# Where VectorE and ScalarE take up a row's end: places from a forecast, a combination without transposes, and own terms two rows at a time

### What does this kernel compute?

```python
def cheb(x, L, weight):                    # K = 4
    terms = [x, L @ x]
    for _ in range(2, 4):
        terms.append(2.0 * (L @ terms[-1]) - terms[-2])
    return einsum("kni,kio->no", stack(terms), weight)
...
def sage(X, adj, W, b):
    deg = clip(sum(adj, axis=1) + 1.0, 1.0)
    h = (adj @ X + X) / deg
    out = relu(concatenate([X, h], axis=1) @ W + b)
    return out / maximum(norm(out, axis=1), 1e-12)
...
x = x + cheb(relu(layernorm(x)), adj, w_cheb)
x = x + sage(relu(layernorm(x)), adj, W, b)
```

### Which lines change?

1. **Places from a forecast.** The host planner now forecasts when each strip is turned (`turned`) and each unit done (`unit_done`), from fixed prices. VectorE turns strips ahead of a row's epilogue as long as they are forecast to be turned by the time of the combination (plus up to 8 us of slack where the vector is needed late), their place in the ring is free by then, and the buffers of sums allow it. By these formulas the epilogue comes after the second to fourth strip of the next row in sweep 1 (later than before in rows 0 to 3 and 5 to 15), after the first or second in the short rows of sweep 2, after the third or fourth in the long ones, in sweep 3 up to the sixth strip of what follows, and mostly after the third or fourth in the final rows of sweep 4. Both halves of the epilogue now follow each other directly.
2. **ScalarE's sums.** Before the copy of a row it sums the strips forecast to be turned up to 6 us after the row's end (none to five of what follows); the rest of those that the epilogue's place needs come after the copy, before the root. There are four buffers of sums instead of two.
3. **Combination without transposes.** The weights for `sum_p` get an identity as further columns (192 columns in sweep 1, 128 in sweep 2), so that what was transposed comes out of the same product. `ps_lin` and `ps_tr` become `ps_out`, two banks.
4. **Joined rows.** Where a row has at most two single blocks and begins and ends with a pair, the singles go into one half of `ps_pair`; it then has no `ps_single`, no `sum_s`, and no product with it. These are rows (1,14), (2,13) to (2,0), (3,4), (3,6), (3,8), (3,12), (3,13).
5. **Own terms in two rows at once.** Row C < 8 of sweep 1 transposes the vectors of C and C + 8, one into each half of the partitions (the second by an ordinary product with the identity), and one product per chunk makes both own terms in `ps_own`; VectorE adds both to `res` at once. Rows 8 to 15 have none.

```diff
+        alone = [J for _, J0, w in pieces for J in range(J0, J0 + w) if self.kind(J) == SINGLE]
+        self.joined = self.has_pair and 0 < len(alone) <= JOINED * H and \
+            self.kind(self.units[0][1][0]) == PAIR == self.kind(self.units[-1][1][-1])
+        self.has_single = SINGLE in kinds and not self.joined
...
+    for u, (n, i, Js) in enumerate(units):
+        while len(turned) <= i:
+            k = len(turned)
+            w = strips[k][3]
+            freed = unit_done[free_at[k] - 1] if free_at[k] else 0.0
+            queue[narrow[k]] = max(queue[narrow[k]], freed) + (NARROW_LOAD if narrow[k] else GH * max(1.25, 0.165 * w))
+            turning = max(turning, queue[narrow[k]] + LANDING) + 0.15 * steps_of[k] + 1.07 * w
+            turned.append(turning)
+        begin = max(unit_done[-1] if unit_done else 0.0, turned[i])
+        begin += COMBINE * sum(at == u for at in epilogue_at)
+        unit_done.append(begin + cost_to[u + 1] - cost_to[u])
...
+        combined_at = unit_done[at - 1] + COMBINE
+        spare = min(8.0, max(0.0, (unit_done[need - 1] if need > at else combined_at) - combined_at - CHAIN[rows[n].sweep]))
+        ahead = strip_at[at - 1]
+        while ahead + 1 < len(strips) and free_at[ahead + 1] <= row_start[n + 1] and may_sum(ahead + 1, n) and \
+                turned[ahead + 1] <= combined_at + SLACK + spare:
+            ahead += 1
+        end_strip.append(ahead)
+        ahead = first_strip[n + 1]
+        while ahead <= end_strip[n] and turned[ahead] <= unit_done[row_start[n + 1] - 1] + AHEAD and may_sum(ahead, n) and \
+                free_at[ahead] <= row_start[n + 1]:
+            ahead += 1
+        sum_strip.append(ahead)
...
-                ahead = first_strip[n + 1]
-                if n + 1 < len(rows) and free_at[ahead] + 2 < row_start[n + 1]:
-                    ahead += 1
-                sum_rows(ahead)
+                sum_rows(sum_strip[n])
...
                 last.then_inc(s_evac, 1)
+                sum_rows(end_strip[n] + 1)
                 if n in root_rows:
-                    sum_rows(steps_to.index(end_step[n]))
...
-                    nc.vector.tensor_tensor(x1, x1, lin, ALU.add)
+                    then(nc.vector.tensor_tensor(x1, x1, lin, ALU.add))
+                    if C < OWN:
+                        own = res[:].rearrange("p (k m c) f -> p k m c f", k=2, c=CB)[:, :, C, :, :]
+                        nc.vector.tensor_tensor(own, own, ps_own[:].rearrange("p c k f -> p k c f"), ALU.add)
...
-                    if ended < begun and step > end_step[ended]:
-                        epilogue_end(ended)
-                        ended += 1
...
+                    while finished < len(rows) and step >= end_step[finished]:
+                        epilogue(finished)
+                        if finished in root_rows:
+                            epilogue_end(finished)
+                        finished += 1
...
                     if row.sweep == 1:
-                        nc.tensor.matmul(both, S, rhs_s1[:], start=True, stop=False)
+                        if row.C < OWN:
+                            nc.tensor.matmul(ps_own[:, c, :, :], XT, rhs_x1[:], start=True, stop=True)
                         if row.has_pair:
-                            nc.tensor.matmul(lin, PR, rhs_p1[:], start=False, stop=False)
-                        last = nc.tensor.matmul(lin, XT[0:F, :], rhs_x1[:], start=False, stop=True)
+                            last = nc.tensor.matmul(whole, PR, rhs_p1[:], start=True, stop=not row.has_single)
+                        if row.has_single:
+                            last = nc.tensor.matmul(both, S, rhs_s1[:], start=not row.has_pair, stop=True)
...
-                if row.sweep in (1, 2) and row.has_pair:
-                    for c in range(CB):
-                        last = nc.tensor.transpose(ps_tr[:, c, :, :], sum_p[:, P * c:P * c + P], ident[:])
...
+                            elif row.joined:
+                                side = F if row.sweep == 2 else 0
+                                last = nc.tensor.matmul(ps_pair[n % 2][side:side + F, cells],
+                                                        vec[:, CB * J + c, single_slot, :], moving,
+                                                        start=False, stop=False)
+                                single += 1
```

More of the change, by code:

```diff
@@ L190, in cheb_sage_kernel @@
     sum_strips = [i for i, (n, _, _, _) in enumerate(strips) if rows[n].summed(i - first_strip[n])]
-    x_rows = [n for n, r in enumerate(rows) if r.sweep == 1 or r.sweep == 4 and r.final]
+    x_rows = [n for n, r in enumerate(rows) if r.sweep == 1 and r.C < OWN or r.sweep == 4 and r.final]
     root_rows = [n for n, r in enumerate(rows) if r.sweep >= 3 and r.final]
@@ L239, in cheb_sage_kernel, with may_sum @@
     extra_rows = [n for n, r in enumerate(rows) if r.sweep > 1 and sums_of(n)]
+    def may_sum(i, n):
+        r = strips[i][0]
+        return r not in extra_rows or extra_rows.index(r) < SUMS or extra_rows[extra_rows.index(r) - SUMS] < n
+    turned, unit_done, queue, turning = [], [], [0.0, 0.0], 0.0
+    for u, (n, i, Js) in enumerate(units):
[9 more added lines that the diff above has]
+        unit_done.append(begin + cost_to[u + 1] - cost_to[u])
+    end_strip, sum_strip = [], []
+    for n, at in enumerate(epilogue_at):
+        if n + 1 == len(rows):
+            end_strip.append(len(strips) - 1)
+            sum_strip.append(len(strips))
+            continue
+        need = first_need.get(n, n_units)
+        combined_at = unit_done[at - 1] + COMBINE
[10 more added lines that the diff above has]
+        sum_strip.append(ahead)
+    end_step = [steps_to[i + 1] for i in end_strip]
     adj_v = adj.rearrange("(a c r) m -> a r c m", a=Q, r=32)
@@ L433, in sum_rows @@
                     lo, hi = row.summed(i - first_strip[n])
[L434 to L436 removed]
+                    if row.sweep > 1 and extra_rows.index(n) >= SUMS:
+                        act.wait_ge(s_degsum, extra_rows.index(n) - SUMS + 1)
+                    into = row_sums[:, row.C, :] if row.sweep == 1 else more_sums[:, extra_rows.index(n) % SUMS, :]
                     for p in range(steps_of[i]):
@@ L454, in _ @@
                         act.wait_ge(s_lin, x_rows[x_rows.index(n) - 1] + 1)
-                    nc.scalar.activation(vec_t[0:F, :], ps_xt[0:F, :], ACT.Copy).then_inc(s_xtc, 1)
+                    kept = slice(0, P if row.sweep == 1 else F)
+                    nc.scalar.activation(vec_t[kept, :], ps_xt[kept, :], ACT.Copy).then_inc(s_xtc, 1)
                 act.wait_ge(s_unit, row_start[n + 1])
@@ L540, in epilogue @@
                 sl = slice(CB * C, CB * C + CB)
-                x1, pt = res[:, sl, :], part[:, sl, :]
-                lin, new, tr = ps_lin[:, :, 0, :], ps_lin[:, :, 1, :], ps_tr
+                x1, pt = by_bank(res[:, sl, :]), by_bank(part[:, sl, :])
+                scratch = by_bank(tmp[:])
+                lin, new, partial = combination(0), combination(1), combination(2)
                 if row.sweep == 4 and row.final and C == 0:
@@ L578, in epilogue @@
                     else:
-                        last = nc.vector.memset(pt, 0.0)
+                        last = nc.vector.memset(part[:, sl, :], 0.0)
                     last.then_inc(s_read, 1)
-                    then(centre(vec[:, sl, 1, :], x1, sl, CB))
+                    then(centre(vec[:, sl, 1, :], res[:, sl, :], sl, CB))
                     then(nc.vector.tensor_tensor(tmp[:], vec[:, sl, 1, :], vec[:, sl, 1, :], ALU.mult))
@@ L655, in transpose_vector @@
                     pe.wait_ge(s_xtc, xts[0])
-                src_slot = 0 if row.sweep == 1 else 1
-                for c in range(CB):
-                    last = nc.tensor.transpose(ps_xt[0:F, P * c:P * c + P], vec[:, CB * row.C + c, src_slot, :], ident[:])
+                first = row.sweep == 1
+                for k, C in enumerate((row.C, row.C + OWN) if first else (row.C,)):
+                    for c in range(CB):
+                        chunk = vec[:, CB * C + c, 0 if first else 1, :]
+                        if k:
+                            last = nc.tensor.matmul(ps_xt[F:P, P * c:P * c + P], chunk, ident[:], start=True, stop=True)
+                        else:
+                            last = nc.tensor.transpose(ps_xt[0:F, P * c:P * c + P], chunk, ident[:])
                 last.then_inc(s_xt, 1)
```

115 lines of the change are left out of this document (55 added, 60 removed).

### What did one profiled run look like?

One profiled execution on the slowest core, in us unless ns is written; L12 is line 12 of the kernel. 1 busy time (PEld: TensorE's weight loads), 2 busy tenths in 40 slices (PEclk: granted clock), 3 DMA queues, 4 the chain that ended last, 5 costly groups with the idle time before them and its releaser, 6 DMA issues.

```text
span 2428.2 us, 29911 instructions
## 1 busy us (share of the span) xinstructions
PE 2102.4 (87%) x12104; PEld 1645.5 (68%) x12104; DVE 1661.0 (68%) x1260; ACT 688.3 (28%) x1667; POOL 1345.5 (55%) x1437
## 2 busy tenths in 40 slices
PE   2888899999999989999999867787888999977776
PEld 1555567788888867878888655566777777845554
DVE  7876877577776447666766454764666768588787
ACT  2444341543433146212123443511112221200010
POOL 5766655556555256357665252525574756667761
PEclk9999999999999989999999988888999999988898
DMA  9999999989998769689988777658896999999995
GB/s 277 366 368 357 348 355 348 324 297 349 319 309 304 228 172 296 234 297 302 318 273 305 213 220 236 203 179 290 263 278 221 362 322 339 305 365 317 298 262 154
DMA packets 225099, 702.67 MB, mean 289 GB/s; under 512 B 48834, under 2 KB 79554, under 8 KB 224962
## 3 DMA queue, kind: packets, MB, share of 16 engines
q0 software_dynamic: 168192, 664.89, 81.0%
q1 hardware_dynamic: 51776, 34.64, 5.6%
q10 hardware_dynamic: 4994, 1.25, 0.4%
HBM read 698.55 MB, written 2.10 MB: 289 GB/s over the span
## 4 chain that ended last, share of the span: by engine, by line
PE 74%; DVE 16%; issue 4%; ACT 3%; DMA 2%; POOL 2%; SPq 0%; DVEq 0%; ACTq 0%
PE ps_pair L736 52%; PE ps_single L742 15%; DVE ring L621 11%; POOL ring L392 2%; ACT ring L441 2%; DMA ring<-in_adj_dram,index 1%; PE ps_lin L700 1%; PE ps_lin L699 1%; PE ps_lin L690 1%; PE ps_lin L695 1%; PE ps_lin L684 1%; PE ps_lin L687 1%; PE ps_tr L703 1%; PE ps_lin L696 1%; ACT sum_s L460 0%
## 5 line engine op out<-in xcount | busy, mean ns | idle before, releaser
L392 POOL DMA_INDIRECT ring<-in_adj_dram,index x1424 | 1344.0, 944 | 1029.3 <-issue 402.8
L621 DVE STREAM_TRANSPOSE ring<-ring 128x2048 f32<-128x2048 f32 (+7 forms) x742 | 1479.3, 2053 | 164.9 <-ACT ring L441 141.2
L736 PE MATMUL ps_pair<-ring,vec 128*128 128x256 f32 x5760 | 1316.1, 389 | 104.4 <-DVE ring L621 79.2
L736 PEld LDWEIGHTS ps_pair<-ring,vec 128*128 128x128 f32 x5760 | 1109.4, 195 | 298.8 <-issue 108.6
L742 PE MATMUL ps_single<-ring,vec 128*64 128x256 f32 x4864 | 611.3, 405 | 186.2 <-DVE ring L621 180.6
L441 ACT ACTIVATE ring<-ring 128x1024 f32<-128x1024 f32 (+7 forms) x736 | 576.7, 788 | 428.7 <-DMA ring<-in_adj_dram,index 428.2
L742 PEld LDWEIGHTS ps_single<-ring,vec 128*64 128x64 f32 x4864 | 357.8, 145 | 408.9 <-issue 199.7
L460 ACT ACTIVATE sum_s<-ps_single 128x512 f32<-128x512 f32 x76 | 45.2, 594 | 935.5 <-PE ps_pair L736 470.2
L552 DVE TENSOR_TENSOR row_sums<-row_sums,more_sums 128x16 f32<-128x16 f32 x30 | 5.3, 177 | 312.2 <-PE ps_lin L696 167.7
L441 ACT ACTIVATION_READ_ACCUMULATOR ring<-ring 128x1 f32 x736 | 139.6, 190 | 0.0
L556 DVE TENSOR_TENSOR res<-res,ps_lin 128x256 f32<-128x256 f32 x16 | 6.7, 419 | 125.2 <-PE ps_tr L703 118.3
(11 more groups left out here) (79 smaller groups left out, 522.5 us busy)
## 6 DMA issues: line engine op xcount, KB each, us to landing
ring<-in_adj_dram,index POOLq DMA_INDIRECT x1424, 7.1
ring<-in_adj_dram SPq DMA_DIRECT2D x160, 96.0 KB, 2.4
ring<-in_adj_dram SPq DMA_DIRECT2D x160, 64.0 KB
ring<-in_adj_dram SPq DMA_DIRECT2D x160, 32.0 KB
out_dram<-vec SPq DMA_DIRECT2D x64, 32.0 KB
res<-in_x_dram SPq DMA_DIRECT2D x4, 256.0 KB, 7.6
res<-in_x_dram ACTq DMA_DIRECT2D x4, 256.0 KB, 8.7
tmp<-in_L_gnn_weight_dram ACTq DMA_DIRECT2D x2, 64.0 KB
```

Of the source, the lines that this page charges most:

```text
L392: pool.indirect_dma_start(strip_of(i)[:, g, :], None, adj_q, bass.IndirectOffsetOnAxis(ap=index[:, 0:1], axis=0), element_offset=(QN * (g ...
L621: nc.vector.transpose(blocks, blocks).then_inc(s_turned, 1)
L736: last = nc.tensor.matmul(ps_pair[n % 2][:, cells], vec[:, CB * J + c, :, :], moving, start=(pair == 0), stop=(pair == pairs - 1))
```

### How fast was the old version?

| what | value |
|---|---|
| time, median of 3 runs | 2426.03 us (2421.19 to 2430.94) |
| the profiled execution | 2430.03 us, of which the span of its instructions is 2428.2 us |
| mean granted TensorE clock | 0.938 |
| data read | 698.55 MB, 289 GB/s over the span |
| busy: TensorE, VectorE, ScalarE | 87%, 68%, 28% |

### What was predicted before the run?

Bound by transfers in rows 0 to 8, TensorE's work in rows 9 to 15 and most of sweep two, VectorE's order in sweep three. Terms -16 - 14 + 6 - 90 - 15 = -129: 2430 to 2301, median 2297; range 2250 to 2375.

### Did it help?

Change in run time: -6.2%.

The changed kernel takes 2276.5 us (median of 8 runs) against 2427.2 (median of 8): ratio 0.938, 95% interval 0.9367 to 0.9394.

A forecast was written before the change was run, and what follows sets the result against it.

The forecast's parts named there:

- The clock comes back too: Rival: closing gaps also restores TensorE's clock in 1384 to 1680, 25 of up to 34 us more: 2272; chance 0.15.
- Third sweep, -90: 1384 to 2147: of 104.6 us of TensorE's waits for turned strips and new vectors, 90 fall away (bounds -45, -104.6).
- the sum above moves work at its present speed: Whole sum: counts work at its present granted clock, leaving out up to 34 us from a faster clock.
- First stage, -16: Rows 0 to 8, 0 to 482: new order brings the transfer-bound stage (344 GB/s) nearer 458 us, saving 16 (0 to 24).
- Rows 9 to 15, -14: 482 to 868, TensorE-bound: lighter combinations, 2.2 us instead of 4.2, and no own transposes, save 14 us (8 to 20).
- The ledger behind it: Rows 9 to 15: seven combinations save 14 us, transposes 3; joined row 14 costs 3.7 against 0.9 saved.
- Second sweep, +6: 868 to 1384: joined rows and sums behind copies cost more than early strips and shorter combination save: +6 us (-8 to +15).
- The stall at (2,6): Second sweep, near 1050: two sums and four turns stand behind row (2,7)'s copy, 1063 instead of 1058, 5 us later.
- Fourth sweep, -15: 2147 to the end: VectorE's 38.9 us of waits for the combination go, giving 15 us (0 to 35); VectorE over 90% busy.
- The slower rival, combination held: Rows (2,15) to (3,15): finished combinations wait behind strips put ahead, 4.5 us in each of 43 rows: 2491; chance 0.07.
- Load takes the place of the order: Rival: loads arrive just in time, keeping half of the third sweep's 90 us, nothing of fourth and first: 2373; chance 0.17.

The follow-up runs named there:

- run 1: Kernel before with only points 1 and 2 of the change (VectorE's and ScalarE's places, four buffers of sums, epilogue halves together): 2291.3 us, ratio 0.9448.
- run 9: Changed kernel with the forecast's slack at -8 us in place of 1, taking up 64 of 76 row ends mostly one strip earlier: 2382.7 us, ratio 0.9816.
- run 11: Changed kernel with ScalarE's old rule for the sums ahead of a row's copy, VectorE's new places kept: 2314.1 us, ratio 0.9541.
- run 2: Changed kernel with the old places of VectorE, ScalarE and the second epilogue half; new combination, joined rows and own terms kept: 2402.8 us, ratio 0.9904.
- run 6: Changed kernel with the forecast's slack at 14 us in place of 1, putting 52 rows' combinations one to three strips later: 2433.6 us, ratio 1.0029.
- run 10: Changed kernel with the forecast's slack at 5 us in place of 1, taking up 24 row ends one strip later: 2305.2 us, ratio 0.9518.
- run 5: Changed kernel without joined rows and with ScalarE summing the first strip of (2,6) before copying row (2,7): 2251.7 us, ratio 0.9277.
- run 3: Changed kernel, but ScalarE sums the first strip of (2,6) before it copies row (2,7): 2261.2 us, ratio 0.9311.
- run 7: Changed kernel with own terms taken row by row in rows 0 to 15, each with its own transposes and products: 2296.1 us, ratio 0.9468.
- run 4: Changed kernel without joined rows (JOINED = 0): 2263.5 us, ratio 0.9315.
- run 8: Changed kernel with strips of up to 4 blocks, instead of up to 3, loaded by SyncE and not GpSimd: 2314.6 us, ratio 0.954.

### Why the prediction came out as it did

Predicted 2297, range 2250 to 2375; measured 2276.5. The time is faster and inside the range, and the main mechanism is shown by runs 1, 9 and 11. But the forecast's sum was 20 us too slow (30 between the traced executions, 2301 against 2270.5), and the case it came out as is the rival *The clock comes back too* (2272), to which I gave 0.15. The forecast's own range was narrower than its terms allow: their bounds add up to 2234 to 2388, not 2250 to 2360. By terms:

- *Third sweep, -90; measured -119.6.* The waits were sized right: in run 1 TensorE's idle time fell by 86.9 us, and waits for turned strips went from 88.9 to 5.1 (3.3 in the changed kernel). The error is the step "the sum above moves work at its present speed". In run 1 the busy time of the same records fell by 27.2 us. That this is close to the 25 that the rival priced is partly luck: it looked at 1384 to 1680 alone, with up to 34 us to win, and there it was 13.6; the other 13.7 came from rows (3,9) on, which it left out. The nine third sweeps read in this way fall in one line (TensorE idle us, busy us, granted clock): before 128, 640, 0.90; run 2 128, 636, 0.92; run 6 100, 625, 0.93; run 9 78, 622, 0.94; run 11 67, 618, 0.95; run 10 57, 618, 0.96; run 1 42, 613, 0.97; run 5 37, 612, 0.97; changed 36, 613, 0.98. Runs 1 and 5 have before's count of records, the others some 50 fewer. Where gaps go, the work itself gets faster, by some 3 us for 10 us of gap. This is what the Trainium skill says in "TensorE: Matmul & The Clock Gate", "Why this matters for your kernels": idle gaps between bursts put the clock back to half. The trace agrees, with 0.50 right behind the wait of 10.64 us in run 3's windows; behind waits of 2 to 3 us it did so in some executions and not in others. I had its price from the earlier trace rows and still kept it out of the sum. It should have been a term.
- *First stage, -16; measured -21.2.* Run 1 has 17.5 of it, the order as predicted. Run 2 gains 2.5 there, where I costed the lighter combinations at nothing because transfers set the pace. The rate that I took for a limit, 344 GB/s, was none: the stage now moves 357.
- *Rows 9 to 15, -14; measured -14.6,* and a combination at 2.19 us as predicted. The ledger behind it holds only as a sum: run 7 puts 18.7 us on the own terms, and the new form of the rest takes 4 us back (rows 9 to 15 took 377.2 us before and 381.4 in run 7), of which joined row (1,14) is 3.4 by run 4.
- *Second sweep, +6; measured +9.7.* The short rows up to (2,14) gained 8.5 where I said 7.4. The stall at (2,6) was foreseen in place, cause and length: the copy, two sums and four turns, 12.5 us from the copy's start in both, about 4 more than the gap before. But rows (2,7) and (2,6) lost 13.7 us instead of 5: the gap put the clock down for what follows it (some 2.5 us, run 3), and one row earlier, in this traced execution, so did a wait of 3.45 us, which I had not seen (15.2 us for 12.2, 3 more). The joined long rows cost 0.4 us each for the 0.5 predicted. Against the new combination without joining, though, joining costs 6 to 13 us in all (run 4): the 8 records it saves with S are cheaper than the alternation it gives up.
- *Fourth sweep, -15; measured -14.1.* VectorE is 85% busy there, where I had forecast over 90; TensorE's waits for turned strips fell from 69.8 to 48.6 us. What bounds it now isn't settled (run 8).
- *The slower rival, combination held,* did not happen, but it is real: run 6 reaches it with 52 row ends one to three strips later, and loses 157 us. I gave "most vectors are needed only several units later" as the reason against it; runs 10 and 6 show that the margin is small, one strip later in 24 rows already costs 29 us.
- *Load takes the place of the order* (2373): the DMA share in the later third sweep rose from 0.89 to 0.97, and VectorE's waits for a DMA over the whole span by 131 us; in the third sweep TensorE saw almost nothing of them, 3.3 us before turned strips.

### What carries over to other kernels?

An engine that runs in program order and serves two others wants its shared step at the right place, and here both sides are steep: a slack 4 us larger in the planner cost 29 us and one 9 us smaller cost 106, so tune such a constant by runs on both sides. When a change closes gaps of TensorE, add the faster work to the sum: in the same stage read the busy time of the same records at the two granted clocks, not only the idle time. Watch for a copy that waits for a row's end with ready work queued behind it: ScalarE's 39.6 us of idle time before it was the sign, and one strip moved ahead gave 15 us (run 3).

### What did the hardware show unexpectedly?

- A product with 192 columns takes 0.32 us for its two records and one with 128 columns 0.22 (starts at 619.06, 619.38 and 619.60). In run 7, with a product of 64 partitions and 64 columns between them, that one takes 0.36 and the other two 0.43 and 0.31 (629.30, 629.66, 630.09, 630.40): the smallest of the three is not the cheapest, and its neighbours grow with it.
- Eight records that all write one half of the output take 1.94 us, twice the 0.9 us of those that alternate between halves.
- After a wait of 2 to 3 us TensorE's clock fell in some executions and not in others: 3.17 us in run 2 left it at 1.00, after 1.99 us in run 11 it was 0.88. Waits of 9 to 12 us before row (2,6) cost each time: in the eight traces that have one, its first 24 records took 7.1 to 8.3 us, in the other five 5.2 to 5.3.
- With strips of four blocks on SyncE's queue, its transfers stood in the chain for 22.3 and 23.9 us at a time, at the end of the third sweep and in the last stage, while GpSimd loaded beside it.
